# Order of two waits in front of VectorE's scan and state in a recurrence

## What was changed

In front of the scan the wait for ScalarE's gates (`l_act`) is named before the wait for the kept product (`l_hc`); in front of the state the wait for the cell's tanh (`l_tc`) is named before that for the output gate (`l_oact`). No instruction of work, operand, buffer or semaphore count changes.

```diff
             for n in range(STEPS):
                 r, t = n // W, n % W
+                dve.wait_ge(s("l_act"), n + 1)
                 if n > 0:
                     dve.wait_ge(s("l_hc"), n)
-                dve.wait_ge(s("l_act"), n + 1)
                 nc.vector.tensor_tensor_scan(cell[:, :, :].rearrange("p b k -> p (b k)"),
                                              gates, scan_add[:, :, :].rearrange("p b k -> p (b k)"), 0.0, ALU.mult, ALU.add).then_inc(s("l_c"), 1)
+                dve.wait_ge(s("l_tc"), n + 1)
                 dve.wait_ge(s("l_oact"), n + 1)
-                dve.wait_ge(s("l_tc"), n + 1)
                 nc.vector.scalar_tensor_tensor(out=hr[:, n % (2 * W), :], in0=tog[:, :], scalar=1.0, in1=tcell[:, :],
                                                op0=ALU.add, op1=ALU.mult).then_inc(s("l_h"), 1)
```

## The computation

```python
def step(carry, xs):
    h, c = carry
    xi_t, xf_t, xg_t, xo_t = xs
    i_t = jax.nn.sigmoid(xi_t + h @ V_i)
    f_t = jax.nn.sigmoid(xf_t + h @ V_f)
    g_t = jnp.tanh(xg_t + h @ V_c)
    o_t = jax.nn.sigmoid(xo_t + h @ V_o)
    c_new = h * c + i_t * g_t
    h_new = o_t * jnp.tanh(c_new)
    return ((h_new, c_new), h_new)
(_, _), hs = lax.scan(step, (h0, c0), (xi, xf, xg, xo))
```

## The kernel as it stood

| what | value |
|---|---|
| median of 3 runs | 957.62 us (957.61 to 960.35) |
| span of the profiled execution | 952.8 us |
| recurrence in the trace | 146.0 to 560.6 us |
| busy in that stretch: PE, DVE, ACT, POOL | 315.97, 206.59, 174.54, 8.84 us |
| granted TensorE clock in it, share of full speed | 0.50 |
| scans (L1320), states (L1324) | 256 each |
| records of the offset matmul L524 in it (two to a matmul) | 96 |

### Profiler output for the unedited kernel

The page is one execution under the profiler, slowest core; times in us unless marked ns, Lnnn a source line. Parts: engine busy times, 40 slices in busy tenths (PEclk is TensorE's granted clock), DMA queues, the critical chain, the costliest instruction groups (busy, mean ns, idle before and its releaser), DMA issues.

```text
span 952.8 us, 18695 instructions
## 1 busy us (share of the span) xinstructions
PE 800.3 (84%) x6356; PEld 594.2 (62%) x6356; DVE 570.5 (60%) x1752; ACT 556.2 (58%) x1664; POOL 366.6 (38%) x297
## 2 busy tenths in 40 slices
PE   5899987777777776789988768999689999899995
PEld 3587875555655555566666547889446666466663
DVE  3888854556456466334344346887457667467765
ACT  3676752333355365334444355777478888588884
POOL 0878620000000000003000007874268888588884
PEclk7999995555555555555555556999689999899998
DMA  9700000000001100000000000000000100200001
GB/s 224 175 2 1 2 1 1 1 1 1 0 1 78 78 1 1 1 0 1 1 1 1 1 1 1 2 1 2 1 1 2 59 21 2 80 1 2 2 1 23
DMA packets 5860, 18.54 MB, mean 19 GB/s; under 512 B 1093, under 2 KB 2822, under 8 KB 5254
## 3 DMA queue, kind: packets, MB, share of 16 engines
q1 hardware_dynamic: 5478, 17.21, 6.2%
q10 hardware_dynamic: 288, 0.13, 0.1%
HBM read 9.47 MB, written 0.52 MB: 10 GB/s over the span
## 4 chain that ended last, share of the span: by engine, by line
PE 41%; POOL 22%; DVE 13%; issue 11%; ACT 11%; DVEq 1%; POOLq 1%; DMA 0%; SPq 0%; ACTq 0%
POOL zw L1007 21%; PE bank L558 10%; PE bank L383 6%; PE bank L560 6%; PE bank L400 6%; DVE bank L1320 5%; PE bank L348 4%; DVE hr L1324 4%; ACT bank L885 4%; ACT bank L889 4%; PE bank L524 2%; PE bank L370 1%; DVE hid L1089 1%; PE bank L315 1%; PE bank L413 1%
## 5 line engine op out<-in xcount | busy, mean ns | idle before, releaser
L1007 POOL TENSOR_TENSOR zw<-hid,zw 128x512 f16<-128x512 f32 x176 | 203.9, 1159 | 49.3 <-ACT zw L928 38.9
L558 PE MATMUL bank<-hr,lv 64*64 64x8 f32 x512 | 97.0, 261 | 98.8 <-DVE hr L1324 98.4
L966 POOL TENSOR_TENSOR st<-tent,tentx 128x768 f32<-128x768 f32 x72 | 112.2, 1589 | 173.3 <-DVE tentx L1081 123.8
L1443 DVE SCALAR_TENSOR_TENSOR hid<-bank,wsc,st 128x512 f32<-128x512 f32 x176 | 131.9, 750 | 76.0 <-ACT st L932 70.1
L558 PEld LDWEIGHTS bank<-hr,lv 64*64 64x64 f32 x512 | 72.8, 201 | 158.4 <-DVE hr L1324 158.2
L885 ACT ACTIVATE bank<-bank 64x16 f32<-64x16 f32 x256 | 39.2, 153 | 196.8 <-PE bank L560 196.5
L604 PE MATMUL bank<-st,wh 128*128 128x512 f16 x352 | 136.9, 389 | 11.5 <-POOL st L1000 5.4
L932 ACT ACTIVATE st<-bank,wsc 128x512 f32<-128x512 f32 x176 | 120.9, 687 | 39.8 <-PE bank L605 22.0
L605 PE MATMUL bank<-st,wl 128*128 128x512 f16 x352 | 136.8, 389 | 0.0
L966 POOL TENSOR_TENSOR st<-sq 128x768 f32<-128x768 f32 x9 | 13.2, 1498 | 309.3 <-DVE sq L1309 308.5
L1320 DVE TENSOR_TENSOR_SCAN bank<-bank,scan_add 64x24 f32<-64x24 f32 x256 | 52.9, 207 | 127.8 <-ACT bank L885 127.5
(11 more groups left out here) (184 smaller groups left out, 1340.4 us busy)
## 6 DMA issues: line engine op xcount, KB each, us to landing
w13s<-w SPq DMA_DIRECT2D x8, 704.0 KB, 17.9
w2f<-w SPq DMA_DIRECT2D x4, 384.0 KB, 25.4
w13s<-wh SPq DMA_DIRECT2D x2, 704.0 KB, 3.7
w13s<-wl SPq DMA_DIRECT2D x2, 704.0 KB, 5.0
wh<-w13s SPq DMA_DIRECT2D x2, 704.0 KB, 3.9
wl<-w13s SPq DMA_DIRECT2D x2, 704.0 KB, 5.1
w2f<-w2p SPq DMA_DIRECT2D x2, 384.0 KB, 4.9
w2p<-w2f SPq DMA_DIRECT2D x2, 384.0 KB, 5.7
```

The costliest lines, as they stand in the source:

```text
L558: nc.tensor.matmul(both[:, 0, t, :], lv[:, C:2 * C], prev, start=False, stop=True, skip_group_check=True)
L966: nc.gpsimd.tensor_tensor(st[p][:, t, k:k + KG, :].rearrange("p k (y x) -> p k y x", x=16), ty, tx, ALU.mult)\
L1007: nc.gpsimd.tensor_tensor(hl[:, u % MR, :], hid[:, u % MR, :], hh[:, u % MR, :], ALU.subtract)\
L1443: nc.vector.scalar_tensor_tensor(out=hid[:, u % MR, :], in0=bank[2 + u % 2][:, :], scalar=wsc[:, 5:6], in1=silu[:, u % 2, :], op0=ALU.mult ...
```

## On the chip

New time over old: 0.965, so faster.

The changed kernel takes 923.99 us (median of 4 runs, 923.03 to 925.93) against 957.62 us: a ratio of 0.965, 95% interval 0.9631 to 0.9668. It is 33.6 us faster.

A forecast was written before the change was run, and what follows sets the result against it. The recurrence's chain across three engines was taken to bound each step, except 48 that TensorE fills. Two hops of 0.07 us in 208 steps give 29 us, less about 1: 957.6 - 28 is about 930 us, range 924 to 938.

The forecast's parts named there:

- The price of a hop: Recurrence, ScalarE to VectorE before scan and state: a separate wait for the late result costs 0.07 us of each 0.10 us hop.
- Nothing else takes over: Recurrence step: both hops lie on the chain, the output-gate activation still fits, so a step can lose 0.14 us.
- The count of steps: Recurrence: 208 of 256 steps gain 0.14 us, 29 us; 48 with an offset matmul gain nothing; about 1 us off for nearly full steps.
- The strongest counter-argument: From the expert stage: if the first-named wait is separate, each hop grows 0.07 us, about 987 us; chance of slower 0.09.
- The PSUM half: Part of the 987 us case: the 0.10 us hop is simply what a small result in PSUM costs.

## Looking back

### Why the prediction was right, and where it was too small

The main cause. VectorE's scan and state each name two waits; the instruction carries the one named first, and the other becomes a wait instruction ahead of it. Before, that one held ScalarE's late result, so result, wait instruction (0.02 us) and start of the work (0.04 us) followed each other on the chain of every step. The change puts an old result there, which has long been met. Both hops fell from 0.10 to 0.03 us, and the recurrence went from 413.8 to 382.8 us between its first and last scan, with the same instructions and nearly the same busy times: 31 us of the 33.6 by which the kernel got faster.

- **The price of a hop, 0.07 us, was right.** It was read from a hop of 0.10 us with two waits named, against 0.03 us at an instruction of the second convolution that names one. With the scan alone reordered the kernel took 941.8 us and that stretch lost 15.8 us; with only the wait for the output gate taken away from the state it took 942.8 us and the stretch lost 15.2 us. The Trainium skill, Perfetto Trace Analysis, section Identifying Dependency Chains, says that instructions waiting on several engines may have such wait instructions put ahead of them with the other conditions. This trace agrees: there are 256 of them in front of the scan, which waits for ScalarE and for VectorE's own product. In front of the state there are 256 as well, though both of its counts come from ScalarE, and none when it names one wait.
- **Nothing else takes over, right in the main.** The output gate on ScalarE still ends in time, about 0.01 us ahead of the scan. In the 35 steps that load the bias of an input projection, with no offset work beside it, TensorE is now nearly full: its idle time in such a step went from 0.17 to 0.03 us. They still gave 0.135 us each, like the rest.
- **The count of steps was too small.** The prediction counted nothing for all 48 steps with an offset matmul, because TensorE was taken to fill them, and took off 1 us more for other nearly full steps. Mean lengths of the kinds of steps, scan to scan, from the two traces, and the sum saved:

```
other work of TensorE in the step          steps   before us  after us   saved us
all without an offset matmul but three       204   1.58-1.62  1.44-1.48  28.5
offset matmul alone                           16   1.58       1.44        2.2
offset matmul and something else              32   1.70-1.91  1.70-1.91   0.2
transpose of offsets or spread of scales,
  with a bias or a row's variance              3   1.58-1.86  1.58-1.86   0.0
```

  The 16 with an offset matmul alone had room and shrank like the rest. The 32 that have a projection, a bias or a row's mean or variance beside it are set by TensorE and didn't move: that part of the step was right. The trace of the kernel before tells them apart: from the first gate matmul of a step to that of the next, TensorE is never idle in the 35 steps of the last two rows, and idle for 0.22 us or more in each of the 16. The 220 steps that shrank gave 30.7 us, 0.14 us each, not 28.
- **The rest of the distance isn't the change's.** 923.99 us lies 6 us under the forecast of 930 and at the very edge of the range (924 to 938). 3 us of it are the recurrence. The other 3 aren't in the trace: the profiled spans differ by 30.1 us, and other runs of the kernel before had medians of 955.46, 956.58 and 958.31 us. That much is spread between runs, so how near the edge the time fell says nothing of the mechanism.
- **The strongest counter-argument, about 987 us, was rightly set aside, though half of it is true in its own loop.** VectorE's instruction in the expert loop names ScalarE's result first and still starts 0.12 us after it, which could have meant that the first name is the separate one, and that 0.10 us is what a small result in PSUM costs. In that loop, whose counts come from a register, the first name is the separate one: the trace of the kernel before has a register operation of 40 ns on the line in front of the work in 174 of 176 cases, and the counts listed with the records show that this operation waits for ScalarE's result and the work itself for TensorE's, named second.

```profile
L1442 DVEq ALU_OP  x174: 40/40/40, 695.2 to 939.3; - x174
```

  So there, too, the late result goes through an instruction in front of the work: 0.04 us until it starts, 0.04 us for it, 0.04 us to the work. In the recurrence, whose counts are constants, the second name is the separate one. That the other order would shorten the hop in the expert loop was not tried. The PSUM half is refuted: with the state's other wait taken away, the same small result was followed in 0.03 us.

### What to carry to other kernels

Where an instruction waits for several constant counts on a short dependent chain, name the one that arrives last first, and look in the chain of waits for a queue piece between the result and the work: here each cost about 0.07 us, two per step made 0.14 of a step of 1.58 us, and a second one in between (the late result named third of four) cost another 0.10 us per hop. In the expert loop, with counts from a register, the first name was the separate wait, so read there from the trace which instruction waits for what before choosing an order. A wait that another already implies is best not named, as it turns the single wait into two. Count the gain only in steps where no other engine fills the time, and read that from the idle time of each kind of step: steps with an offset matmul had 0.25 us on average or none.

### What the runs showed that was not expected

- With three waits named the two that are not carried share one instruction; it lasts about 50 ns if met, and its record covers the waiting (median 185 ns in front of the state). When the late result is in such a pair the hop is 0.09 us, slightly shorter than with a single separate wait (0.10 us): the kernel with one more name took 0.9969 of the time before, and the stretch of scans 407.9 us instead of 413.8.
- The Trainium skill, Perfetto Trace Analysis, section Sequencer-only Instruction (DRAIN, etc), says of such an instruction that the profiler shows only its execution and not its semaphore wait. The single waits, which run in VectorE's queue, agree, 21 ns however long they waited. The pairs do not: in front of the state 185 ns where the late result was in the pair, 50 ns where it wasn't; there the measurement decides.
- With four names the order of execution is not that of the names: the third one alone came first, then a pair. With the late result named second of four the kernel took 954.24 us, with it third 1004.73 us.
